# Attention and factored convolution on 8 cores: one maximum, one join and one weight split moved to later steps

## The chip, the cores and the metric

The kernel runs on all 8 cores of one Trainium2 chip; each core works on one of the 8 images and nothing is exchanged between cores. The metric is the device time of the slowest core, in microseconds (us), as the median over several executions. Engines are named as in the profile: PE (TensorE), DVE (VectorE), ACT (ScalarE), POOL (GpSimd) and SP (SyncE, here the engine that issues DMAs).

## What is computed

```python
x = x + attention(group_norm(x), query_proj, key_proj, value_proj, out_proj)
x = x + conv3x3(group_norm(x), weight) + bias
# attention: tokens n = 1024 pixels, 8 heads h of width 64, one set of keys and values for all heads
attn = softmax(einsum('bnhk,bmk->bnhm', q, k), axis=-1)
o    = einsum('bnhm,bmv->bnhv', attn, v)
# convolution: its weight is a product of three factors
weight = einsum('pqhw,op,qi->oihw', core_tensor, last_factor, first_factor)
```

`x` is (8, 512, 32, 32) in float32.

## The kernel before

Every large product is made in three passes over a high and a low part of each operand, so each tensor that PE reads exists twice (`ph`/`pl`, `v1`/`v2`, `qa`/`qb`, `w3h`/`w3l`). The work of a core is: the first group norm, keys, values and the first queries (a "head" of about 31 us), then a long attention loop, then the output projection, the second norm and the convolution.

The attention loop goes over 16 **subunits** s (a head with one half of the tokens), each cut into 4 **steps** k of 256 keys; g = 4s + k counts the steps. I write low(g) for "the low part of step g". In step g:

- PE makes the scores of step g, four products (`st<-qa,ka` at line 930 and `st<-qb,kb` at line 937, twice). The very first `qb` product of a subunit waits for the semaphore `max_row`: row 64 of `qb` holds the negated maxima of that subunit's queries, so that the subtraction of the softmax is part of the product.
- ACT makes the exponential twice, `pf` (full, line 752) and `ph` (high, line 755). DVE makes `pl = pf - ph` for the first half (line 1277 in the function `low`, semaphore `low_dve`), POOL for the second half (line 587, `low_pool`).
- PE makes the outputs of step g - 2 in two halves of three products (lines 952, 953, 956). The third, on `pl`, waits for `low_dve` in the first half and `low_pool` in the second.

The maxima come from **ring** products: for each subunit there are eight products `ring<-ka,qa` (line 919, numbered n = 0 to 7) into two banks in turn. DVE takes the maximum over each (`reduce_max`, line 1349). A ring product needs the bank that was read two products ago, so it waits for `max_read`. When all eight are read, `join_max` (line 1356) makes the 4 final columns, and SP copies them by a small DMA into row 64 of `qb` (line 402). `ahead_tiles(s, k)` is the hand-made table of which ring products stand in step (s, k); both PE and DVE follow it. Where `ahead_early` holds, the first of them stands right behind the scores on PE, and ahead of low(g - 1) on DVE.

POOL has small jobs beside its half of `pl`: among them the split of the last factor's weights into `w3h` (line 534) and `w3l` (line 536), which are first read at the far end of the kernel. They are made from `last_raw`, which shares its room with `onorm`, written on POOL in step (2, 1) at the earliest.

All orders are written by hand; each engine works through its own list in that order, and semaphores join them.

Of the kernel before, what the change touches and what calls it, by code (L numbers as in the profile page):

```python
# [16 lines left out]
def build_program(nc, x, kvq_w, query_w, out_w, first_w, core_w, last_w, bias_w, out):  # L17


    _, C, HGT, WID = x.shape  # L20
    N = HGT * WID
    CT = C // P
# [12 lines left out]
    SUBS = 2 * UNITS  # L35
# [26 lines left out]
    QUERY_WEIGHTS_SCALED_AT, QUERY_WEIGHTS_HIGH_AT, QUERY_WEIGHTS_LOW_AT = (  # L62
        {(0, 2): 1, (1, 0): 2}, {(0, 3): 1, (1, 1): 2}, {(1, 0): 1, (1, 3): 2})
    UNIT_ORDER = [(0, 0), (0, 1)] + [(p, 0) for p in range(1, PAIRS)] + [(p, 1) for p in range(1, PAIRS)]
    LAST_WEIGHTS_AT = (0, 1)


    RESULTS = HALVES * CT
# [14 lines left out]
    with ctx:  # L83
# [145 lines left out]

        def ahead_tiles(s, k):  # L230

            if s == 0 and k < 2:
                return [(1, n) for n in ((2, 3, 4), (5, 6))[k]]
            if k == 3:
                return [(s + 2, n) for n in (0, 1) if s + 2 < SUBS]
            return [(s + 1, n) for n in ((2, 3), (4, 5, 6), (7,))[k] if s + 1 < SUBS]

        def ahead_early(s, k):

            return not (k == 3 and s % 2 == 0)  # L240
# [9 lines left out]
        def max_tile(s, n):  # L250

            return (n % QT, n // QT) if s == 0 else (n // 2, n % 2)
# [21 lines left out]
        def ring_bank(item):  # L274
            if item[:2] == ("max", 0):
                return first_max_bank[item[2] % 3]
            if item == ("queries", 2):
                return ob[:, 1, :]
            return ring[:, place[item] % 2, :]
# [19 lines left out]
        def unit_slot(t, u):  # L299

            pair, j = unit_at(u)
            return t[:, pair, half(j)]
# [10 lines left out]
        def max_rows(s):  # L313
            return 16 * (s + max(0, s - BROKEN))
# [14 lines left out]
        def piece(n):  # L329
            return n // HALVES, half(n % HALVES)  # L330
# [142 lines left out]
        def _(pool):  # L473
# [105 lines left out]
            for g in range(G):  # L579
# [4 lines left out]
                if g >= 2:  # L584
# [3 lines left out]
                                   ph[:, g % 2, cols].bitcast(F32), ALU.subtract).then_inc(low_pool, 1)  # L588
                if step == LAST_WEIGHTS_AT:
                    pool.wait_ge(last_loaded, 16)  # L590
# [684 lines left out]
        def _(dve):  # L1275
# [3 lines left out]
            def statistics(norm, n):  # L1279
                c, j = n // HALVES, n % HALVES  # L1280
                dve.bn_stats(norm.stats[:, c, 2 * j:2 * j + 2, :].rearrange("p a b -> p (a b)"),  # L1281
                             x1[:, c, half(j)]).then_inc(norm.stat_done, 1)
# [15 lines left out]
            def variance(norm, c, bank):  # L1298
                dve.wait_ge(norm.var_made, c + 1)
                dve.tensor_reduce(norm.vsum[:, c:c + 1], bank[:, 0:PARTS + 1], AX.X, ALU.add).then_inc(norm.vsum_done, 1)  # L1300
# [28 lines left out]
            def queries_low(u):  # L1329
                dve.wait_ge(q_hi, u)  # L1330

                dve.wait_ge(q_lo, u - 1)
                if u > 2:

                    dve.wait_ge(ql_spread, (u - 2) * 32)
                lo(tokens(qs[:, u % 2, 1, :]), pixels(ring_bank(("queries", u))), tokens(qs[:, u % 2, 0, :]), q_lo)
# [6 lines left out]
            def reduce_max(s, n):  # L1343
                item = ("max", s, n)
                dve.wait_ge(ring_made, made[item])
                if n == 0 and s >= 1:
                    dve.wait_ge(max_done, s)
                t, j = max_tile(s, n)
                dve.tensor_reduce(nmax2[:, t, j:j + 1], ring_bank(item), AX.X, ALU.max,  # L1349
                                  negate=True).then_inc(max_read, 1)  # L1350

            def join_max(s):
                dve.wait_ge(max_read, 2 * QT * (s + 1))
                if s >= 2:
                    dve.wait_ge(max_row, max_rows(s - 1))
                dve.tensor_reduce(nmax[:, s % 2, :], nmax2[:], AX.X, ALU.min).then_inc(max_done, 1)

            def low(g):

                dve.wait_ge(exp_full, g + 1)  # L1360
                dve.wait_ge(exp_hi, g + 1)
                if g >= 2:
                    dve.wait_ge(av_made, g - 1)
                lo(pl[:, g % 2, 0:HALF], pf[:, g % 2, 0:HALF], ph[:, g % 2, 0:HALF], low_dve)
# [44 lines left out]
            def finished_low(c):  # L1409
                scaled_low(n2, c, w1l[:, c, :], first_raw[:, c, :], w1h[:, c, :])  # L1410
                centred_low(n2, c)

            def late_reciprocal(i):
                dve.wait_ge(late_sums, i + 1)
                dve.reciprocal(rect[:, i, :], sums_bank[:, :, 0]).then_inc(rec_done, 1)
                dve.wait_ge(rec_done, BROKEN + i + 1)
                dve.tensor_copy(rect_wide[i], rect[:, i, :].rearrange("p (t n) -> p t n", n=1).to_broadcast([P, QT, KD])
                                ).then_inc(late_rec_wide, 1)

            def late_normalised(i):  # L1420
                dve.wait_ge(late_rec_spread, i + 1)
                for a in range(2):
                    mm = dve.tensor_tensor(onorm_late[a * KD:(a + 1) * KD, i * BLK:(i + 1) * BLK],
                                           osum[0:KD, i, a * BLK:(a + 1) * BLK], rec_bank[i][:, a * BLK:(a + 1) * BLK],
                                           ALU.mult)
                mm.then_inc(late_norm, 1)

            def late_low(i):
                dve.wait_ge(o_hi, UNITS + i)
                dve.tensor_tensor(late_slot(otl, i), onorm_late[:, i * BLK:(i + 1) * BLK],  # L1430
                                  late_slot(oth, i).bitcast(F32), ALU.subtract).then_inc(o_lo, 1)

            for s in range(SUBS + 1):
                for k in range(STEPS):
                    g = s * STEPS + k
                    ahead = ahead_tiles(s, k)
                    if ahead and ahead_early(s, k):
                        reduce_max(*ahead.pop(0))
                    if s + 1 < SUBS and k == 2:
                        join_max(s + 1)  # L1440
                    if 1 <= g <= G:
                        low(g - 1)
                    if k == 3 and 1 <= s <= BROKEN:
                        t = s - 1
                        dve.wait_ge(sums_turned, (t + 1) * 16)
                        if t >= 2:
                            dve.wait_ge(rec_stored, (t - 1) * 16)
                        dve.reciprocal(rect[:, t % 2, :], sumt[:, t % 2, :]).then_inc(rec_done, 1)
                    for item in ahead:
                        reduce_max(*item)  # L1450
                    if (s, k) == (0, 1):
                        queries_low(2)
                    if (s, k) in QUERIES_AT:
                        queries_low(QUERIES_AT[s, k])
                    if (k == (1 if s == SUBS - 4 else 2) and s >= 4 and s % 2 == 0 and s < SUBS) or (s, k) == (SUBS - 1, 3):
                        u = (s - 4) // 2 if s < SUBS - 1 else UNITS - 2
                        dve.wait_ge(o_hi, u + 1)
                        dve.tensor_tensor(unit_slot(otl, u), onorm[:], unit_slot(oth, u).bitcast(F32), ALU.subtract  # L1458
                                          ).then_inc(o_lo, 1)
                    if (s, k) == (SUBS - 1, 2):  # L1460
                        late_reciprocal(0)
                    if (s, k) == (SUBS, 0):
                        late_normalised(0)
                        late_low(0)
                    if (s, k) in PROJECT_AT:

                        n = PROJECT_AT[s, k]
                        c, cols = piece(n)
                        dve.wait_ge(ring_made, made["project", n])
                        dve.tensor_tensor(x1[:, c, cols], ring_bank(("project", n)), x1[:, c, cols], ALU.add  # L1470
                                          ).then_inc(x1_done, 1)
                    if (s, k) in STATS_AT:
                        n = STATS_AT[s, k]
                        dve.wait_ge(x1_done, n + 1)
                        statistics(n2, n)
                    if (s, k) in SPREAD_AT:
                        mean_and_spread(n2, SPREAD_AT[s, k], ring_bank(("mean", SPREAD_AT[s, k])))
                    if (s, k) in GVAR_AT:
                        variance(n2, GVAR_AT[s, k], ring_bank(("var", GVAR_AT[s, k])))
                    if (s, k) in FINISHED_LOW_AT:  # L1480
                        finished_low(FINISHED_LOW_AT[s, k])
# [145 lines left out]
```

## Time and profile before

| | |
|---|---|
| median of 3 executions | 279.91 us (279.68 to 280.89) |
| the profiled execution | 279.75 us, span 278.0 us on core 5, the slowest |
| the other cores | 276.9 to 277.8 us |
| PE busy | 269.5 us (97%) |
| DVE, ACT, POOL busy | 76%, 64%, 63% |
| granted TensorE clock | 0.996 to 1.000 of 2.4 GHz on every core |

Device time is 1.75 us more than the span, which begins with the first instruction. A PE row of the timeline starts when its product starts and lasts longer than the distance to the next one, since products overlap: it is the distance between two starts that shows the rate, and a distance above the usual one that shows a wait. "x2" in a row is two instructions merged, with their time from the first start to the last end.

### The profile page before, as it was taken

How to read it: one execution, taken by the hardware profiler on the slowest of the kernel's cores; microseconds unless marked ns; L12 is line 12 of the kernel's file. 1: busy time of each engine (PE TensorE's matmuls, PEld its weight loads, DVE VectorE, ACT ScalarE, POOL GpSimd, SP SyncE). 2: the span in 40 equal slices, each digit the busy share in tenths (PEclk: the TensorE clock that was granted, in tenths of full speed). 3: DMA queues.
4: the chain of work that ended last, by engine and by line, in shares of the span. 5: the costliest groups of instructions: out<-in, count | busy, mean ns of one | idle time of the engine just before them, and what ended most of it. 6: DMA issues, size and time to landing. Idle time of an engine off the chain costs nothing.

```text
span 278.0 us, 3693 instructions; the slowest of 8 cores (276.9 to 278.0 us)
## 1 busy us (share of the span) xinstructions
PE 269.5 (97%) x1188; PEld 220.8 (79%) x1188; DVE 211.3 (76%) x348; ACT 177.0 (64%) x226; POOL 174.3 (63%) x154
## 2 busy tenths in 40 slices
PE   6999989999999999999999999999999999998994
PEld 4877768888788888888888888888888887776892
DVE  1578798998868867895898599587667695878774
ACT  2568677967757666786776677574456488423651
POOL 6675387779967974764666376747363389704433
PEclk9999999999999999999999999999999999999999
DMA  6940400041204105020512221050100100000007
GB/s 192 307 152 2 105 10 1 4 108 25 57 16 119 57 1 132 4 57 1 133 7 55 68 65 23 1 133 1 21 1 3 16 1 21 0 0 0 5 36 266
DMA packets 14723, 15.34 MB, mean 55 GB/s; under 512 B 8048, under 2 KB 8304, under 8 KB 14704
## 3 DMA queue, kind: packets, MB, share of 16 engines
q1 hardware_dynamic: 14560, 14.85, 21.4%
q8 instruction: 9, 0.15, 0.3%
q10 hardware_dynamic: 144, 0.26, 0.2%
q14 instruction: 10, 0.08, 0.1%
HBM read 7.41 MB, written 2.13 MB: 34 GB/s over the span
## 4 chain that ended last, share of the span: by engine, by line
PE 92%; DVE 4%; DMA 2%; issue 1%; ACT 0%; SPq 0%; DVEq 0%
PE ob L956 11%; PE st L930 11%; PE st L937 10%; PE ob L952 10%; PE ob L953 10%; PE ring L919 10%; PE ring L294 4%; PE ring L295 4%; PE ring L296 4%; PE st L996 2%; DMA x<-x 2%; DVE nmax L1349 1%; PE st L294 1%; DVE pl L1277 1%; PE st L296 1%
## 5 line engine op out<-in xcount | busy, mean ns | idle before, releaser
L587 POOL TENSOR_TENSOR pl<-pf,ph 128x512 fp32r<-128x512 f32 x64 | 85.1, 1332 | 59.7 <-ACT ph L755 55.9
L1349 DVE TENSOR_REDUCE nmax<-ring 128x1 f32<-128x512 f32 x120 | 80.1, 683 | 20.1 <-PE ring L919 19.0
L755 ACT ACTIVATE ph<-st 128x1024 fp32r<-128x1024 f32 x64 | 65.7, 1026 | 32.7 <-PE ob L956 32.7
L752 ACT ACTIVATE pf<-st 128x1024 f32<-128x1024 f32 x64 | 65.8, 1028 | 20.8 <-PE st L937 12.8
L1277 DVE TENSOR_TENSOR pl<-pf,ph 128x512 fp32r<-128x512 f32 x64 | 67.6, 1059 | 0.7 <-issue 0.6
L956 PE MATMUL ob<-pl,v 128*128 128x512 f32 x128 | 50.6, 396 | 0.5 <-DVE pl L1277 0.5
L930 PE MATMUL st<-qa,ka 128*128 128x512 f32 x128 | 51.0, 399 | 0.0
L937 PE MATMUL st<-qb,kb 65*128 65x512 f32 x128 | 50.9, 397 | 0.0
L952 PE MATMUL ob<-ph,v 128*128 128x512 f32 x128 | 50.6, 395 | 0.0
L953 PE MATMUL ob<-ph,v 128*128 128x512 f32 x128 | 50.2, 392 | 0.0
L919 PE MATMUL ring<-ka,qa 128*128 128x512 f32 x120 | 48.5, 407 | 0.6 <-DVE nmax L1349 0.6
L919 PEld LDWEIGHTS ring<-ka,qa 128*128 128x128 f32 x120 | 35.1, 294 | 7.3 <-DVE nmax L1349 2.4
L956 PEld LDWEIGHTS ob<-pl,v 128*128 128x128 f32 x128 | 24.0, 188 | 7.1 <-DVE pl L1277 1.6
L953 PEld LDWEIGHTS ob<-ph,v 128*128 128x128 f32 x128 | 24.1, 188 | 5.5
L937 PEld LDWEIGHTS st<-qb,kb 65*128 65x128 f32 x128 | 24.2, 189 | 5.2
L930 PEld LDWEIGHTS st<-qa,ka 128*128 128x128 f32 x128 | 24.3, 190 | 3.9
L548 POOL TENSOR_TENSOR onorm<-osum,rbc 64x512 f32<-64x512 f32 x14 | 22.0, 1574 | 7.3 <-DVE otl L1458 6.6
L952 PEld LDWEIGHTS ob<-ph,v 128*128 128x128 f32 x128 | 24.3, 190 | 2.5
L1281 DVE BATCH_NORM_STATS2 n_stats<-x 128x6 f32<-128x512 f32 x16 | 10.9, 688 | 5.0 <-DMA x<-x 4.9
L996 PE MATMUL st<-v 128*128 128x512 f32 x24 | 10.9, 594 | 1.8 <-POOL v L475 1.8
L664 ACT ACTIVATE xh<-x,n_gm 128x512 fp32r<-128x512 f32 x16 | 10.8, 711 | 2.8 <-DVE n_gm L1287 2.8
L1277 DVE TENSOR_TENSOR qs<-ring,qs 128x512 fp32r<-128x512 f32 x5 | 3.5, 691 | 11.3 <-ACT qs L659 11.3
(265 smaller groups left out, 389.4 us busy)
## 6 DMA issues: line engine op xcount, KB each, us to landing
qa<-qs SPq DMA_DIRECT2D x28, 128.0 KB, 3.1
qb<-qs SPq DMA_DIRECT2D x14, 128.0 KB, 2.4
rbc<-bounce SPq DMA_DIRECT2D x14, 128.0 KB, 3.2
out<-x SPq DMA_DIRECT2D x7, 256.0 KB, 2.3
x<-x SPq DMA_DIRECT2D x3, 512.0 KB, 6.5
wo_raw<-out_w SPq DMA_DIRECT2D x4, 256.0 KB, 3.5
wo_raw<-query_w SPq DMA_DIRECT2D x1, 768.0 KB, 9.7
core_raw<-core_w SPq DMA_DIRECT2D x1, 576.0 KB, 11.7
```

The source lines that it names most:

```text
L548: pool.tensor_tensor(onorm[rows, :], osum[0:64, t % 2, :], rbc[0:64, t % 2, :], ALU.mult).then_inc(o_norm, 1)
L587: pool.tensor_tensor(pl[:, g % 2, cols], pf[:, g % 2, cols], ph[:, g % 2, cols].bitcast(F32), ALU.subtract).then_inc(low_pool, 1)
L752: act.activation(pf[:, g % 2, :], scores, ACT.Exp).then_inc(exp_full, 1)
L755: act.activation(ph[:, g % 2, :], scores, ACT.Exp).then_inc(exp_hi, 1)
L919: pe.matmul(ring_bank(item), max_queries(s, t), ka[:, half(j)], start=True, stop=True).then_inc(ring_made, 1)
L930: pe.matmul(bank, ka[:, m * P:(m + 1) * P], sub_queries(qa, slice(0, P), s), start=True, stop=False)
L937: mm = pe.matmul(bank, kb[0:65, m * P:(m + 1) * P], sub_queries(qb, slice(0, KD + 1), s), start=False, stop=True)
L952: pe.matmul(bank, v1[:, m, :], ph[:, g % 2, cols], start=(m == 0), stop=False)
L953: pe.matmul(bank, v2[:, m, :], ph[:, g % 2, cols], start=False, stop=False)
L956: mm = pe.matmul(bank, v1[:, m, :], pl[:, g % 2, cols], start=False, stop=(m == MT - 1))
L1277: return dve.tensor_tensor(dst, full, high.bitcast(F32), ALU.subtract).then_inc(s, 1)
L1349: dve.tensor_reduce(nmax2[:, t, j:j + 1], ring_bank(item), AX.X, ALU.max, negate=True).then_inc(max_read, 1)
```

## The change

```diff
-    LAST_WEIGHTS_AT = (0, 1)
+    LAST_WEIGHTS_AT = (1, 2)
...
-            if s == 0 and k < 2:
-                return [(1, n) for n in ((2, 3, 4), (5, 6))[k]]
+            if s == 0 and k < 3:
+                return [(1, n) for n in ((2, 3, 4), (5,), (6, 7))[k]]
...
-                    if s + 1 < SUBS and k == 2:
+                    if 1 <= s < SUBS - 1 and k == 2:
                         join_max(s + 1)
                     if 1 <= g <= G:
                         low(g - 1)
...
                     for item in ahead:
                         reduce_max(*item)
+                    if (s, k) == (0, 2):
+                        join_max(1)
```

Three things change, all in the first two subunits. Ring product 6 of subunit 1 moves from step (0, 1) to step (0, 2), on PE and with its reduction on DVE. The join of subunit 1's maxima stands behind low(1) and behind both reductions of step (0, 2), where it stood ahead of low(1). And POOL makes `w3h` and `w3l` in step (1, 2), not (0, 1). ACT's and SP's lists are the same as before.

On PE the first place is step (0, 1): three ring products (4, 5 and 6 of subunit 1) stood ahead of the scores of step 2.

```order
 L930 MATMUL st<-qa,ka 128x512
 L937 MATMUL st<-qb,kb 128x512
-L919 MATMUL ring<-ka,qa 128x512 [waits max_read] x3
+L919 MATMUL ring<-ka,qa 128x512 [waits max_read] x2
 L930 MATMUL st<-qa,ka 128x512 [waits exp_hi]
 L937 MATMUL st<-qb,kb 128x512
```

Two remain, so the scores of step 2 come one product sooner. The second place on PE is step (0, 2), between the two halves of the outputs of step 0.

```order
 L953 MATMUL ob<-ph,v 128x512
 L956 MATMUL ob<-pl,v 128x512 [waits low_dve]
+L919 MATMUL ring<-ka,qa 128x512 [waits max_read]
 L952 MATMUL ob<-ph,v 128x512
 L953 MATMUL ob<-ph,v 128x512
```

Here ring product 7 now stands; product 6 has taken its old place right behind the scores. On DVE, steps (0, 1) to (0, 3): `pl<-pf,ph` is low(0), low(1) and low(2) in turn, `qs<-ob,qs` the low part of the third query tile.

```order
 L1349 TENSOR_REDUCE nmax<-ring 128x1 [waits ring_made] x5
 L1277 TENSOR_TENSOR pl<-pf,ph 128x512 [waits exp_hi,exp_full]
-L1349 TENSOR_REDUCE nmax<-ring 128x1 [waits ring_made]
 L1277 TENSOR_TENSOR qs<-ob,qs 128x512 [waits q_lo,q_hi]
 L1349 TENSOR_REDUCE nmax<-ring 128x1 [waits ring_made]
+L1277 TENSOR_TENSOR pl<-pf,ph 128x512 [waits exp_hi,exp_full]
+L1349 TENSOR_REDUCE nmax<-ring 128x1 [waits ring_made]
 L1356 TENSOR_REDUCE nmax<-nmax 128x4 [waits max_read]
-L1277 TENSOR_TENSOR pl<-pf,ph 128x512 [waits exp_hi,exp_full]
 L1277 TENSOR_TENSOR pl<-pf,ph 128x512 [waits av_made,exp_hi,exp_full]
```

Of the two reductions and the join that stood ahead of low(1), one reduction and the join are now behind it. On POOL, steps (1, 0) to (1, 3): the split of the last factor's weights now stands behind low(6).

```order
 L524 TENSOR_TENSOR wql<-wo_raw,wqh 128x512 [waits wq_hi]
-L587 TENSOR_TENSOR pl<-pf,ph 128x512 [waits av_made,exp_hi,exp_full] x3
+L587 TENSOR_TENSOR pl<-pf,ph 128x512 [waits av_made,exp_hi,exp_full] x2
+L534 TENSOR_SCALAR w3h<-onorm 128x512 [waits last_loaded]
+L536 TENSOR_TENSOR w3l<-onorm,w3h 128x512 [waits last_hi]
+L587 TENSOR_TENSOR pl<-pf,ph 128x512 [waits av_made,exp_hi,exp_full]
 L524 TENSOR_TENSOR wql<-wo_raw,wqh 128x512 [waits wq_hi]
 L587 TENSOR_TENSOR pl<-pf,ph 128x512 [waits av_made,exp_hi,exp_full] x2
```

Low(7) on POOL and what follows it stand behind two more instructions; low(2), in the first subunit, stands behind two fewer.

## Rows read from the trace of the kernel before

**Rows 1.** The page: its head line, and the chain that ended last, by engine.

```profile
span 278.0 us, 3693 instructions; the slowest of 8 cores (276.9 to 278.0 us)
...
PE 92%; DVE 4%; DMA 2%; issue 1%; ACT 0%; SPq 0%; DVEq 0%
```

**Rows 2.** Timeline of PE: start, us, engine, line, operation [idle before <-releaser].

```profile
34.77 0.63 PE L919 MATMUL ring<-ka,qa 128*128 128x512 f32 x2
35.95 0.62 PE L919 MATMUL ring<-ka,qa 128*128 128x512 f32 x1 [0.55 <-DVE nmax L1349]
36.41 0.40 PE L930 MATMUL st<-qa,ka 128*128 128x512 f32 x1
...
40.13 0.40 PE L953 MATMUL ob<-ph,v 128*128 128x512 f32 x1
40.98 0.50 PE L956 MATMUL ob<-pl,v 128*128 128x512 f32 x1 [0.46 <-DVE pl L1277]
41.32 0.40 PE L919 MATMUL ring<-ka,qa 128*128 128x512 f32 x1
...
42.70 0.40 PE L937 MATMUL st<-qb,kb 65*128 65x512 f32 x1
42.94 0.40 PE L930 MATMUL st<-qa,ka 128*128 128x512 f32 x1
```

**Rows 3.** Timeline of DVE, steps (0, 1) to (0, 3).

```profile
35.21 1.29 DVE L1349 TENSOR_REDUCE nmax<-ring 128x1 f32<-128x512 f32 x2 [0.48 <-PE ring L919]
36.53 0.69 DVE L1277 TENSOR_TENSOR pl<-pf,ph 128x512 fp32r<-128x512 f32 x1
...
37.74 0.68 DVE L1277 TENSOR_TENSOR qs<-ob,qs 128x512 fp32r<-128x512 f32 x1
38.34 0.68 DVE L1349 TENSOR_REDUCE nmax<-ring 128x1 f32<-128x512 f32 x1
39.05 0.16 DVE L1356 TENSOR_REDUCE nmax<-nmax 128x4 fp32r<-128x8 f32 x1
39.13 1.79 DVE L1277 TENSOR_TENSOR pl<-pf,ph 128x512 fp32r<-128x512 f32 x1
```

**Rows 4.** Timeline of POOL, steps (0, 1) and (0, 2).

```profile
38.39 0.61 POOL L534 TENSOR_SCALAR w3h<-onorm 128x512 fp32r<-128x512 f32 x1
39.08 1.30 POOL L536 TENSOR_TENSOR w3l<-onorm,w3h 128x512 fp32r<-128x512 f32 x1
40.34 1.74 POOL L587 TENSOR_TENSOR pl<-pf,ph 128x512 fp32r<-128x512 f32 x1
```

**Rows 5.** Timeline of ACT: the high exponential of step 0.

```profile
34.12 1.02 ACT L755 ACTIVATE ph<-st 128x1024 fp32r<-128x1024 f32 x1
```

**Rows 6.** The row of maxima: its DMA issue for subunit 1, and line 402's landings.

```profile
39.24 0.51 SPq L402 DMA_DIRECT2D qb<-nmax  x1
...
DMA to landing us min/median/max: 1.9/1.9/2.3
```

**Rows 7.** Timeline of DVE, steps (2, 0) and (2, 1).

```profile
55.70 1.21 DVE L1277 TENSOR_TENSOR pl<-pf,ph 128x512 fp32r<-128x512 f32 x1
...
58.47 1.40 DVE L1277 TENSOR_TENSOR pl<-pf,ph 128x512 fp32r<-128x512 f32 x1
59.80 2.11 DVE L1349 TENSOR_REDUCE nmax<-ring 128x1 f32<-128x512 f32 x3
```

**Rows 8.** Timeline of POOL, steps (1, 2) to (2, 1).

```profile
52.34 1.29 POOL L587 TENSOR_TENSOR pl<-pf,ph 128x512 fp32r<-128x512 f32 x1 [0.62 <-ACT ph L755]
...
56.33 1.74 POOL L524 TENSOR_TENSOR wql<-wo_raw,wqh 128x512 fp32r<-128x512 f32 x1
58.04 1.29 POOL L587 TENSOR_TENSOR pl<-pf,ph 128x512 fp32r<-128x512 f32 x1
```

**Rows 9.** Timeline of PE, step (2, 2).

```profile
60.53 0.65 PE L919 MATMUL ring<-ka,qa 128*128 128x512 f32 x1
61.01 0.40 PE L952 MATMUL ob<-ph,v 128*128 128x512 f32 x1
```

## The prediction, made before the changed kernel ran

> **What bounds the kernel now.** I read the page first. The chain that ended last is 92% PE [rows 1], so a change pays only where it takes idle time off PE, and costs only where it puts some there. Then I read PE's timeline through the first subunits, looking at the distance between starts. The usual one is 0.23 us, as from 42.70 to 42.94 [rows 2]; anything above it is a wait. Up to step (1, 0) there are two large ones.
>
> The first is at ring product 6 of subunit 1. The two products in the merged row start at 34.77 and 0.23 later, at 35.00; product 6 starts at 35.95. It waited for the reduction of product 4, the first of the two that DVE began at 35.21 [rows 2, 3]. Lost: 0.95 - 0.23 = 0.72, and the next start is another 0.46 away, 0.23 more than usual, because this product's weights could be loaded only after the wait. In all 0.95 us.
>
> The second is at the third product of the outputs of step 1: from 40.13 to 40.98 is 0.85, so 0.62 lost, and from 40.98 to 41.32 another 0.11 for the restart [rows 2]. In all 0.73 us. Its releaser is DVE's low(1), which began at 39.13 and took 1.79 [rows 3].
>
> Why it took so long is seen by laying the two timelines side by side. Low(0) took 0.69 on DVE. Low(1) began at 39.13, just after POOL began `w3l` at 39.08; `w3l` ended at 40.38 and low(1) at 40.92, 0.54 later. And POOL's next, at 40.34, took 1.74 where the same operation alone takes 1.29 [rows 3, 4, 8]. So a DVE subtraction of two SBUF tensors that begins under a POOL instruction ends about 0.55 after it, and the next POOL instruction is some 0.44 longer. The two later pairs agree: DVE 58.47 + 1.40 = 59.87 is 0.54 after POOL's 58.04 + 1.29 = 59.33; and POOL's 1.74 at 56.33 lies behind such a meeting with DVE's subtraction at 55.70 [rows 7, 8]. The query subtraction at 37.74, with one input in PSUM, kept its 0.68 [rows 3]. The Trainium skill, "SBUF — State Buffer", section on the two separate sides, says the same: DVE with two SBUF inputs and GpSimd share a port pair under an exclusive lock held for the whole instruction. By that rule, the trace agrees; the numbers here are the trace's.
>
> **The change, part by part.** All times below are on the profile of before.
>
> *Ring product 6 leaves step (0, 1).* PE goes from product 5 (35.00) to the scores of step 2, which need `ph` of step 0: 34.12 + 1.02 = 35.14 [rows 5]. So they start at 35.23, without a wait. Product 6 follows them, four starts later at 36.16, when the reduction of product 4 (about 35.87) is over. The 0.95 us are gone.
>
> *What is late next.* The outputs of step 0 now come sooner: their third product would start at 35.23 + 7 x 0.23 = 36.86. It needs DVE's low(0), 36.53 + 0.69 = 37.22 [rows 3], which nothing in the change moves. It starts at 37.26: 0.40 of waiting, and 0.11 for the restart. Added: 0.51.
>
> *Low(1) on DVE.* Its list is now: low(0) 36.53, the query subtraction 37.14, reduction of product 6 37.74, low(1) 38.34 (starts are 0.60 apart, as 37.74 and 38.34 are now). POOL's split is no longer there; its half of step 1 ends as `w3h` starts, 38.39, and its half of step 2 can't begin before `ph` of step 2, some 39.7. So low(1) takes about 0.69 and ends by 39.03. PE asks for it at: 37.26, then 0.34, then 10 starts of 0.23, 39.9. No wait: the 0.73 are gone.
>
> *The join.* Reduction of product 7 at 38.94, ended at 39.62, join at 39.65 instead of 39.05, 0.60 later. Its DMA was issued 0.19 after the join's start (39.05, 39.24) and lands 1.9 after issue, 2.3 at most [rows 3, 6]: 39.84 + 1.9 = 41.74, seen by PE at perhaps 41.85. On PE the second product of the scores of step 4 would start at 39.93 + 7 x 0.23 = 41.56. It waits 0.29, and 0.11 for the restart. Added: 0.40, with bounds of 0.2 (seen at once, no restart) and 0.8 (the 2.3 landing). Behind it on PE stands everything. In the kernel before this row had 1.5 us to spare.
>
> Sum for the first subunit: -0.95 - 0.73 + 0.51 + 0.40 = **-0.77 us**; or by the starts themselves, the third product of the scores of step 4 moves from 42.94 to 41.85 + 0.34 = 42.19, 0.75 earlier. DVE, ACT and POOL hang on PE and on each other from there and move with it; the SP queue has the same order, and all its waits are for these engines.
>
> *The split in step (1, 2).* I keep before's clock, as if nothing had moved. POOL's low(6) ends at 52.34 + 1.29 = 53.63. `w3h` is under DVE's low(6) at that moment: 0.61 + 0.44, to 54.65. `w3l` 0.08 later, 1.30, to 56.02. DVE's low(7) begins at 55.70, under `w3l`, and ends at 56.57; it ended at 56.91. POOL's low(7) then 55.98 to 57.72 (1.74), the query weights 57.68 to 58.97, where DVE's low(8), at 58.47, begins under them and ends at 59.52, where it ended at 59.87. POOL's low(8) 58.93 to 60.67, and its low(9) starts there, where it started for ACT's sake anyway at 60.65. PE asks for none of these POOL halves before 59.0 and 62.1. So 2.35 us of work more on POOL cost PE nothing; they lie in the gaps in which POOL waited for ACT.
>
> There is even a gain to be had: the next wait on PE is ring product 7 of step (2, 2) at 60.53, for a reduction that stood behind low(8) [rows 7, 9]; from 60.53 to 61.01 are 0.48, 0.25 of it the restart. With low(8) 0.35 earlier that goes. I book **-0.25**; bounds 0 and -0.6, since the small waits that repeat in later subunits may come or go with it.
>
> Total -1.0. Against the profiled execution's 279.75, which lies 0.16 under the median of 279.91: 278.75 to 278.9. I say **278.8 us**. What a measurement of this kernel can tell from no change is about 0.5%, 1.4 us.
>
> **The rivals.**
>
> *Larger gain, 278.0.* The row lands in time and all of the later small waits near 60, 64 and 72 us go: -0.75 - 0.11 - 0.9. For it: each is a matter of 0.1 to 0.3 us. Against: the join is 0.60 later by plain order, and new small waits may come in where old ones go.
>
> *The row of maxima is what is waited for, 279.2.* The landing takes 2.3, or the join slips behind a slower reduction; nothing is gained at 60.5. -0.95 - 0.73 + 0.51 + 0.8 - 0.1 = -0.5. For it: no slack is left by my own sum. Against: line 402's median landing is 1.9.
>
> *The split costs PE more than the first subunit gives, 280.4, slower.* It turns on where DVE's low(7) falls. If it begins after 56.02, when `w3l` is over and POOL's low(7) has the lock, it ends at 57.72 + 0.55 = 58.27, 1.36 later than before; the reduction behind it is 1.36 later, and low(8) falls under POOL's low(8) and ends near 61.2, so that ring product 7 starts near 61.9 and not 60.53. That is +1.4 on a sum of -0.77, and 279.75 becomes 280.4. The margin is 56.02 - 55.70 = 0.32 us. If `w3h` isn't lengthened, low(7) ends at 57.4 and low(8) at 60.4, which costs 0.5 and gives 279.3.
>
> **How the numbers follow.** Forecast (-0.7 to -1.4): 0.52. Larger gain: 0.18. The row, or the half-sized loss on the split: 0.18. Slower: 0.12. The range runs from 278.0 to 280.2: outside lie the slower case and the part of the larger gain beyond 278.0 (0.08), two in ten together. Faster by over 0.5% (under 278.5) is the larger gain and a part of the forecast: 0.26. Slower by over 0.5% (over 281.3) would need the collision to repeat: 0.05. Within 0.5%: 0.69.
>
> **What the profile after would show.** PE: scores of step 2 at 35.2, a wait of 0.4 at the third product of step 0 for DVE, none for low(1), and a wait of about 0.3 for a DMA at the second product of step 4's scores, near 41.9. DVE: low(1) of 0.69 near 38.3, the join near 39.65. POOL: `w3h` near 53 and low(8) of 1.7, no PE row waiting for `low_pool`. Wrong would be a PE wait over 0.5 near 41.9, or one over 0.3 between 56 and 63.

## The result, and the profile after

The changed kernel takes 0.9967 of the time of the kernel before, with a 95% interval of 0.9951 to 0.9983, from 21 executions of each: 0.9 us less (0.5 to 1.4). One more of each kernel (302.5 and 307.6 us) ran with cores at a lower granted clock and is left out. The medians with it are 279.93 us, and 280.50 for the kernel before in the same series; 0.9967 of the 279.91 in the table of the kernel before is 279.0. The profiled execution took 279.43 us, with a span of 277.7 us on core 6. The medians leave a spread of several tenths of a us, since the slowest of eight cores counts and the scores of step 0 start anywhere from 30.0 to 32.7 us (all profiled kernels and cores); the first norm ahead of them waits for `x` to land. So I use a second measure as well: the **lead**, how much sooner than in the kernel before the scores of a later step start, counted on each core from the scores of step 0, as the median of the 8 cores of the profiled execution. It agrees from core to core within a few hundredths up to step 8, and no longer behind it.

PE's timeline after, core 6; it answers to [rows 2]:

```profile
34.79 0.64 PE L919 MATMUL ring<-ka,qa 128*128 128x512 f32 x2
35.26 0.45 PE L930 MATMUL st<-qa,ka 128*128 128x512 f32 x1
35.55 0.40 PE L937 MATMUL st<-qb,kb 65*128 65x512 f32 x1
...
36.72 0.39 PE L953 MATMUL ob<-ph,v 128*128 128x512 f32 x1
37.29 0.51 PE L956 MATMUL ob<-pl,v 128*128 128x512 f32 x1 [0.19 <-DVE pl L1277]
37.64 0.40 PE L919 MATMUL ring<-ka,qa 128*128 128x512 f32 x1
...
39.74 0.39 PE L953 MATMUL ob<-ph,v 128*128 128x512 f32 x1
39.97 0.40 PE L956 MATMUL ob<-pl,v 128*128 128x512 f32 x1
...
41.37 0.40 PE L930 MATMUL st<-qa,ka 128*128 128x512 f32 x1
41.91 0.47 PE L937 MATMUL st<-qb,kb 65*128 65x512 f32 x1
42.22 0.40 PE L930 MATMUL st<-qa,ka 128*128 128x512 f32 x1
```

The two waits of before are gone: the scores of step 2 start 0.24 after the second ring product, and the third product of step 1's outputs stands at 39.97 without a gap. Two smaller ones are there instead. At 37.29 the distance is 0.57 and the next 0.35, so 0.46 lost, to low(0). At 41.91 it is 0.54 and 0.31, so 0.39 lost, at the product that waits for the row of maxima. DVE's timeline, the answer to [rows 3], shows why:

```profile
36.55 0.69 DVE L1277 TENSOR_TENSOR pl<-pf,ph 128x512 fp32r<-128x512 f32 x1
...
38.36 0.68 DVE L1277 TENSOR_TENSOR pl<-pf,ph 128x512 fp32r<-128x512 f32 x1
38.95 0.69 DVE L1349 TENSOR_REDUCE nmax<-ring 128x1 f32<-128x512 f32 x1
39.68 0.16 DVE L1356 TENSOR_REDUCE nmax<-nmax 128x4 fp32r<-128x8 f32 x1
```

Low(1) at 38.36 takes 0.68, not 1.79; the join stands at 39.68.

Later it reads less well. POOL's timeline from step (1, 2) on, for [rows 4] and [rows 8]:

```profile
51.85 1.30 POOL L587 TENSOR_TENSOR pl<-pf,ph 128x512 fp32r<-128x512 f32 x1 [0.96 <-ACT ph L755]
53.12 1.06 POOL L534 TENSOR_SCALAR w3h<-onorm 128x512 fp32r<-128x512 f32 x1
54.27 1.29 POOL L536 TENSOR_TENSOR w3l<-onorm,w3h 128x512 fp32r<-128x512 f32 x1
55.51 1.74 POOL L587 TENSOR_TENSOR pl<-pf,ph 128x512 fp32r<-128x512 f32 x1
57.22 1.29 POOL L524 TENSOR_TENSOR wql<-wo_raw,wqh 128x512 fp32r<-128x512 f32 x1
```

DVE's low(8) and the reductions behind it ([rows 7] before), and PE at ring product 7 of steps (2, 2) and (3, 2) ([rows 9]):

```profile
57.64 1.42 DVE L1277 TENSOR_TENSOR pl<-pf,ph 128x512 fp32r<-128x512 f32 x1
58.98 2.09 DVE L1349 TENSOR_REDUCE nmax<-ring 128x1 f32<-128x512 f32 x3
```

```profile
59.39 0.40 PE L937 MATMUL st<-qb,kb 65*128 65x512 f32 x1
59.71 0.62 PE L919 MATMUL ring<-ka,qa 128*128 128x512 f32 x1
60.18 0.39 PE L952 MATMUL ob<-ph,v 128*128 128x512 f32 x1
...
70.86 0.40 PE L937 MATMUL st<-qb,kb 65*128 65x512 f32 x1
71.56 0.62 PE L919 MATMUL ring<-ka,qa 128*128 128x512 f32 x1 [0.30 <-DVE nmax L1349]
```

Low(8) still takes 1.42, where 1.40 was before, and the wait at 59.71 has not gone (0.32 and 0.47 where 0.23 is usual, 0.33 lost, as before). The one that stood at 63.9 us has (0.2 us); the one at 71.56 is larger (0.70 to the product ahead of it, where before it was 0.37). Summed, the lead is 0.86 us at step 8, 1.07 at step 12, 0.76 at step 20, and 0.73 at the last product.

These are medians. From step 12 on the cores part: the lead at step 20 is 0.71 to 0.87 us on six of them, 0.63 on core 0 and 0.11 on core 3. Cores 1, 2 and 5 have the late wait where core 6 has it, in step (3, 2); the others lose time in step (3, 0), and three of them (3, 4 and 7) at the row of maxima of subunit 3. PE of core 3:

```profile
63.23 0.40 PE L930 MATMUL st<-qa,ka 128*128 128x512 f32 x1
64.16 0.47 PE L937 MATMUL st<-qb,kb 65*128 65x512 f32 x1 [0.53 <-DMA qb<-nmax]
```

0.93 between the two starts, so 0.70 lost. This row landed 4.0 us after its issue on core 3, and 2.0 to 3.4 on the others; in the kernel before the row of subunit 3 took 2.1 to 2.9. The median of 1.9 in [rows 6], taken over one core, doesn't show it. The DMA engines of core 3 were busy for 59.5% of the stretch from 60.0 to 64.5 us with other transfers; that these held the row up is likely, and no run shows it.

### The profile page after: what moved, and what is told of

Same layout as the page of the kernel before. It is cut to its first block, busy times and chain, and to the rows that moved or that the text cites. A ratio compares the mean times of both kernels' runs of the same rounds, so it can differ in the third digit from the quotient of the medians.

```text
span 277.7 us, 3693 instructions; the slowest of 8 cores (275.8 to 277.7 us)
## 1 busy us (share of the span) xinstructions
PE 268.2 (97%) x1188; PEld 219.1 (79%) x1188; DVE 209.5 (75%) x348; ACT 176.7 (64%) x226; POOL 175.0 (63%) x154
## 4 chain that ended last, share of the span: by engine, by line
PE 87%; DVE 5%; DMA 4%; issue 1%; SPq 1%; ACT 0%; DVEq 0%
PE st L937 10%; PE st L930 10%; PE ob L952 10%; PE ob L956 10%; PE ob L953 10%; PE ring L919 10%; PE ring L294 4%; PE ring L295 4%; PE ring L296 4%; DMA x<-x 4%; DVE pl L1277 1%; DVE nmax L1349 1%; PE st L294 1%; DMA qb<-nmax 1%; PE st L296 1%
## 5 line engine op out<-in xcount | busy, mean ns | idle before, releaser
L587 POOL TENSOR_TENSOR pl<-pf,ph 128x512 fp32r<-128x512 f32 x64 | 86.1, 1349 | 58.2 <-ACT ph L755 57.2
L1277 DVE TENSOR_TENSOR pl<-pf,ph 128x512 fp32r<-128x512 f32 x64 | 65.8, 1029 | 1.6 <-ACT ph L755 0.8
L996 PE MATMUL st<-v 128*128 128x512 f32 x24 | 9.4, 513 | 2.8 <-POOL v L475 1.8
```

Of the source, the lines that this page charges most:

```text
L587: pool.tensor_tensor(pl[:, g % 2, cols], pf[:, g % 2, cols], ph[:, g % 2, cols].bitcast(F32), ALU.subtract).then_inc(low_pool, 1)
L1277: return dve.tensor_tensor(dst, full, high.bitcast(F32), ALU.subtract).then_inc(s, 1)
```

## The experiments

All leads in one table, medians of the 8 cores, in us over the kernel before (negative: later). "Time" is the ratio to the kernel before with its 95% interval.

| kernel | step 5 | step 8 | step 12 | step 20 | last product | time |
|---|---|---|---|---|---|---|
| changed | 0.86 | 0.86 | 1.07 | 0.76 | 0.73 | 0.9967 (0.9951 to 0.9983) |
| e1 ring only | 0.87 | 0.39 | 0.41 | 0.39 | 0.39 | 0.9985 (0.9970 to 0.9999) |
| e2 split only | 0.81 | 0.80 | 0.99 | 0.67 | 0.69 | 0.9989 (0.9974 to 1.0004) |
| e3 join early | 1.19 | 1.18 | 1.39 | 1.10 | 1.13 | 0.9971 (0.9950 to 0.9992) |
| e5 low(0) sooner | 0.36 | 0.37 | 0.58 | 0.29 | 0.31 | 0.9984 (0.9966 to 1.0002) |
| e6 = e3, split (1, 3) | 1.19 | 1.19 | 1.52 | 1.42 | 1.43 | 0.9971 (0.9943 to 0.9999) |
| e7 = e3, split (2, 0) | 1.19 | 1.17 | 1.38 | 1.62 | 1.61 | 0.9973 (0.9953 to 0.9993) |
| e8 split twice | 0.85 | 0.85 | -0.17 | 0.07 | 0.04 | 0.9987 (0.9964 to 1.0010) |
| e9 filler | 0.84 | 0.84 | 1.36 | 1.09 | 1.07 | 0.9952 (0.9935 to 0.9969) |
| e10 = e7, filler | 1.18 | 1.18 | 1.39 | 1.62 | 1.62 | 0.9960 (0.9935 to 0.9984) |

The ratios can't tell neighbours in this table apart; the leads can, up to step 8 on every core. At step 20 single cores lie far off the median (0.39 on core 5 of e7, 0.50 on core 7 of e6, 0.25 on core 6 of e2), so there it tells what most cores do. The span averaged over all cores and executions goes with the leads: 277.5 to 277.7 us for the kernel before (in three series), 276.9 for the changed one, 277.2, 276.9 and 276.5 for e1, e2 and e3, 276.3 for e7 and e10.

**e1: ring and join alone.** It is the changed kernel with the split put back. Is the gain from the earlier scores or from the split being away?

```diff
-    LAST_WEIGHTS_AT = (1, 2)
+    LAST_WEIGHTS_AT = (0, 1)
```

> Only the ring product and the join move; the split of the last factor's weights stays in step (0, 1). Measure: the time from the scores of step 0 to those of step 8, 21.66 us in the kernel before and 20.81 in the changed one, 0.86 less. Theory A (each half of the change alone suffices): DVE's low(1) starts near 38.35, a little before POOL's w3h, takes 0.69, and the waits for low(0) (0.5) and for the row of maxima (0.4) are there as in the changed kernel, so the step-8 lead is 0.7 to 0.9 us. Rival B (the two parts add up): the ring part is worth 0.95 - 0.51 - 0.40 = 0.04 us and low(1) stays long, so the lead is 0 to 0.2 us.

The additive rival falls: at step 5 the lead is that of the changed kernel, since low(1) now starts before `w3h` does (37.01 and 37.05 on the slowest core) and takes 0.68. But theory A's 0.7 to 0.9 at step 8 is missed too. POOL is late by the split instead, DVE's subtractions fall under its instructions, and PE pays at step (1, 2). PE of e1, core 4:

```profile
46.89 0.40 PE L937 MATMUL st<-qb,kb 65*128 65x512 f32 x1
47.36 0.62 PE L919 MATMUL ring<-ka,qa 128*128 128x512 f32 x1
47.82 0.39 PE L952 MATMUL ob<-ph,v 128*128 128x512 f32 x1
```

and DVE of e1, core 4:

```profile
45.16 1.55 DVE L1277 TENSOR_TENSOR pl<-pf,ph 128x512 fp32r<-128x512 f32 x1
46.63 2.08 DVE L1349 TENSOR_REDUCE nmax<-ring 128x1 f32<-128x512 f32 x3
```

POOL's low(4) ran there from 44.86 to 46.15. DVE's low(4), begun under it, took 1.55 (0.99 in the changed kernel) and ended 0.56 after it, the reduction behind it came late, and the ring product lost 0.24 + 0.23 us.

**e2: the split alone.** It is the kernel before with only this line changed.

```diff
-    LAST_WEIGHTS_AT = (0, 1)
+    LAST_WEIGHTS_AT = (1, 2)
```

> Only the split moves, to step (1, 2). Theory A: low(1) starts at 39.13 with POOL idle and takes 0.69, so the wait of 0.73 us at the third product of the outputs of step 1 goes, and nothing new comes: the row of maxima is issued at 39.24 as before. The wait of 0.95 at ring product 6 stays. Step-8 lead over the kernel before 0.7 to 0.75 us, within 0.15 us of the changed kernel, so that the ring part adds next to nothing. Rival B (the gain comes from the earlier scores): lead under 0.4 us.

As theory A had it, a little more: 0.80, which is the 0.73 of the second wait and a small restart near 43.7 us that went with it. The wait at ring product 6 stays. So of the changed kernel's 0.86, the ring and join part adds 0.06; all but 0.1 of its 0.95 us is spent on the waits for low(0) (0.46) and for the row (0.39).

**e3: the join ahead of low(1).** The edit to the changed kernel is on DVE alone, in step (0, 2).

```diff
+                    if (s, k) == (0, 2):
+                        reduce_max(*ahead.pop(0))
+                        join_max(1)
                     if 1 <= g <= G:
                         low(g - 1)
...
-                    if (s, k) == (0, 2):
-                        join_max(1)
```

> The changed kernel, but on DVE both reductions of step (0, 2) and the join stand ahead of low(1), as the join did in the kernel before. Theory: the wait near 41.9 is for the row of maxima alone. With the join 0.6 us earlier the row lands near 41.2, before PE asks at 41.6, so that wait (0.30 + 0.08) goes; low(1) ends near 39.8, just before PE asks at 39.97. Step-8 lead over the kernel before 1.2 to 1.25 us (changed kernel 0.86). Rival: PE waits there for something else that moves with low(1) or the queries' low part: lead stays 0.86, or low(1) is now late and takes the 0.38 back.

PE of e3, core 0, at the scores of step 4:

```profile
40.60 0.43 PE L956 MATMUL ob<-pl,v 128*128 128x512 f32 x1
40.87 0.40 PE L919 MATMUL ring<-ka,qa 128*128 128x512 f32 x1
...
42.03 0.40 PE L930 MATMUL st<-qa,ka 128*128 128x512 f32 x1
42.26 0.40 PE L937 MATMUL st<-qb,kb 65*128 65x512 f32 x1
```

The wait at the `qb` product is gone (0.23 where 0.54 was), so it was the row of maxima's. Low(1) is just in time: 0.04 us are lost at 40.60. The lead grows by 0.32 at step 8, to 1.18, just short of the 1.2 that I gave as the least.

**e5: low(0) ahead of a reduction.** Again an edit to the changed kernel.

```diff
-                    if ahead and ahead_early(s, k):
+                    if ahead and ahead_early(s, k) and (s, k) != (0, 1):
                         reduce_max(*ahead.pop(0))
```

> The changed kernel, but on DVE low(0) stands ahead of the reduction of ring product 5. It could start at 35.85 and, undisturbed, end at 36.5, before PE asks at 36.95, and the wait of 0.46 us there would go (lead 1.3 us). If the port is locked for a whole instruction: POOL's low(0) runs from 35.30 to 36.59, so DVE's starts at 35.85, is held, and ends near 37.13, 0.1 sooner than in the changed kernel; the wait shrinks by 0.1 only and the reductions behind come no sooner. Lead then 0.85 to 0.97 us, and DVE's row for low(0) reads 1.25 to 1.3 us and not 0.69.

The row of DVE, core 2, and PE there:

```profile
35.46 1.19 DVE L1277 TENSOR_TENSOR pl<-pf,ph 128x512 fp32r<-128x512 f32 x1
36.57 0.68 DVE L1349 TENSOR_REDUCE nmax<-ring 128x1 f32<-128x512 f32 x1
```

```profile
36.23 0.39 PE L953 MATMUL ob<-ph,v 128*128 128x512 f32 x1
36.70 0.50 PE L956 MATMUL ob<-pl,v 128*128 128x512 f32 x1
37.30 0.63 PE L919 MATMUL ring<-ka,qa 128*128 128x512 f32 x1
37.77 0.40 PE L952 MATMUL ob<-ph,v 128*128 128x512 f32 x1
```

Low(0) took 1.19 and not 0.69, and ended at 36.65, 0.56 after POOL's low(0) (34.81 + 1.28 = 36.09). Here PE's wait did shrink by the 0.1 that I named. The Trainium skill, "SBUF — State Buffer", section on the two separate sides, has DVE and GpSimd hold their shared ports for a whole instruction; by that rule, the trace agrees. But I missed the lead, 0.37 for 0.85 to 0.97: the reduction that low(0) was put ahead of now begins at 36.57, and ring product 7, which needs its bank, waits for it (0.60 and 0.47).

**e6 and e7: the split elsewhere.** Both are e3 with `LAST_WEIGHTS_AT` at (1, 3) and at (2, 0).

> e3_join_early with the split of the last factor's weights in step (1, 3). Measure: how much sooner than in the kernel before the scores of later steps start, counted from the scores of step 0; in e3_join_early 1.18 us at step 8 and 1.10 at step 20 and after. Theory A (the small waits from 57 to 72 us depend only on which POOL instruction DVE's low parts fall under): DVE's low(8) then begins under w3l and ends some 0.5 sooner, so the wait of 0.33 at ring product 7 of step (2, 2) goes: lead 1.2 to 1.5 at step 12. POOL's low(8) ends near 61.0 on the changed kernel's clock, 0.3 before PE asks for it. Rival B (2.35 us more on POOL in a step with other jobs is too much): PE waits for low_pool near 61 us and the lead falls under 1.0.

> e3_join_early with the split in step (2, 0). Theory A: low(7) and low(8) on POOL are back where they were in the kernel before, so the wait of 0.33 near 59 stays; low(9) on POOL comes 1.2 later but still 2 us ahead of PE, DVE's low(9) falls under it and not under the normalisation, and the wait of 0.2 near 63 is gone: lead 1.1 to 1.4 us from step 12 on. Rival B: the normalisation, behind low(9), comes late and something of the third subunit waits for it: lead under 1.0 from step 20 on.

The small waits follow the place. In e6 the one at ring product 7 of step (2, 2) is gone, as expected, one of 0.17 us came for it in step (2, 3), and the lead at step 12, 1.52, is a little above what I gave; in e7 the first stays, and on seven of the eight cores those behind it nearly vanish. PE lost nothing to POOL directly in e7. Its lead at step 12, 1.38, is within the 1.1 to 1.4 that I gave; the 1.62 at step 20 is above it.

**e8: the split made twice.** It is the changed kernel with the two instructions repeated in step (1, 2); PE and the normalisation wait for the second.

```diff
                     split(w3h[:], w3l[:], last_raw, last_hi, last_lo, 1)
+                    pool.wait_ge(last_lo, 1)
+                    split(w3h[:], w3l[:], last_raw, last_hi, last_lo, 2)
```

> The changed kernel with the split of the last factor's weights made twice in step (1, 2), some 2.4 us more on POOL. It measures the cover of the moved split. In the changed kernel POOL's low(7) ends at 57.25 and PE's third product of that half stands at 58.2, so 0.95 us are in hand. Theory A: the second split uses them up; POOL's low(7) ends near 59.8, PE waits 1.6 us for low_pool there, and the lead over the kernel before falls from 0.76 to about -0.9 us: slower than the kernel before by 0.3%. Rival B (POOL has slack enough in its idle times, 37% of the span): lead stays over 0.4.

PE of e8, core 1 (line 958 there is line 956 of the others):

```profile
57.81 0.40 PE L955 MATMUL ob<-ph,v 128*128 128x512 f32 x1
59.49 0.50 PE L958 MATMUL ob<-pl,v 128*128 128x512 f32 x1 [1.28 <-POOL pl L587]
59.83 0.40 PE L921 MATMUL ring<-ka,qa 128*128 128x512 f32 x1
```

The wait is there and of the forecast size: 1.68 - 0.23 + 0.11 = 1.56 us. So the cover of the moved split is less than one more split. What I missed is what follows: with PE held, the waits at 59.7 and 71.6 don't arise, and 0.78 of the 1.56 us come back by step 20. The lead ends at 0.04, not at -0.9.

**e9 and e10: two empty instructions.** Comparing the kernels showed one thing that set them apart. POOL starts low(6) 0.46 to 0.48 us after ACT's `ph` ends, in every kernel whose split stands behind low(6) (the changed one, e2, e3, e5, e6, e7, e8, on all 8 cores), and 0.13 after it in the kernel before and in e1. That is 0.35 us of POOL that my sum did not have. e9 is the changed kernel, e10 is e7, each with this ahead of the split's own line:

```diff
+                if step == (0, 1):
+                    pool.memset(filler[:, 0:1], 0.0).then_inc(filled, 1)
+                    pool.wait_ge(filled, 1)
+                    pool.memset(filler[:, 1:2], 0.0).then_inc(filled, 1)
```

> The changed kernel with two very small memsets (128x1 each) and a wait on POOL in step (0, 1), where the split stood: POOL's list has the same length up to low(6) as in the kernel before. In every kernel whose split stands behind low(6), POOL starts low(6) 0.48 us after ACT's ph of that step ends, and 0.13 where it stands ahead. Theory A (the delay hangs on how many instructions POOL's list has up to there): the lag returns to 0.13, DVE's low(8) ends some 0.35 sooner, and the wait of 0.33 at ring product 7 of step (2, 2) goes, as the prediction had booked; lead over the kernel before 1.1 to 1.3 us at step 12, where the changed kernel has 1.07. Rival B (it hangs on the phase between DVE and POOL): lag stays 0.48, lead 1.0 to 1.1.

> e7_join_split_2_0 (join early, split in step (2, 0)) with the same two small memsets. Theory A: POOL's low(6) again 0.35 sooner. The wait near 59 us in that kernel is for a reduction behind DVE's low(8), which falls under POOL's low(8), and that hangs on the wql instruction lengthened ahead of it; so it stays or shrinks by up to 0.3. Lead at step 20 and after between 1.5 and 1.9 us, against 1.62 without them. Rival B: lag stays 0.48 and the lead is 1.6 within 0.1.

POOL of e9, core 1 (lines are 2 higher):

```profile
51.11 1.29 POOL L589 TENSOR_TENSOR pl<-pf,ph 128x512 fp32r<-128x512 f32 x1 [0.62 <-ACT ph L761]
52.38 1.05 POOL L536 TENSOR_SCALAR w3h<-onorm 128x512 fp32r<-128x512 f32 x1
53.52 1.29 POOL L538 TENSOR_TENSOR w3l<-onorm,w3h 128x512 fp32r<-128x512 f32 x1
54.77 1.74 POOL L589 TENSOR_TENSOR pl<-pf,ph 128x512 fp32r<-128x512 f32 x1
56.47 1.29 POOL L526 TENSOR_TENSOR wql<-wo_raw,wqh 128x512 fp32r<-128x512 f32 x1
```

DVE of e9, core 1:

```profile
54.47 0.89 DVE L1283 TENSOR_TENSOR pl<-pf,ph 128x512 fp32r<-128x512 f32 x1
...
57.24 1.07 DVE L1283 TENSOR_TENSOR pl<-pf,ph 128x512 fp32r<-128x512 f32 x1
```

PE of e9, core 1, at ring product 7 of step (2, 2):

```profile
58.99 0.40 PE L943 MATMUL st<-qb,kb 65*128 65x512 f32 x1
59.23 0.40 PE L925 MATMUL ring<-ka,qa 128*128 128x512 f32 x1
59.47 0.40 PE L958 MATMUL ob<-ph,v 128*128 128x512 f32 x1
```

Theory A holds: the lag is 0.13 again on all cores, low(8) takes 1.07 and not 1.42, the ring product has no wait, and the lead at step 12 is 1.36 against 1.07 (I had given 1.1 to 1.3). The time, 0.9952, is the lowest of the table, but its interval overlaps the changed kernel's. In e10 the lag goes too, but low(8) there falls under POOL's low(8) as before, and the lead stays at 1.62, within the 1.5 to 1.9 that I gave.

## Why the prediction was right where it was, and where it was not

**The first subunit** came out term by term. The waits of 0.95 and 0.73 went (PE after; e2 shows the second alone). The wait for low(0) was 0.46 where I had 0.51, the one for the row 0.39 where I had 0.40, and e3 shows that it is the row's: with the join early it goes. The sum was -0.77; the lead is 0.86. The difference is mostly 0.11 at a ring product near 43.4, which waited for a reduction behind the slow low(2); I had seen it and left it out of the sum.

**"POOL's low(6) ends at 53.63"** is the step that failed, and with it the booked -0.25. On before's clock I moved everything by the same amount, and POOL's low(6) did not follow: with two instructions fewer in POOL's list ahead of it, it starts 0.35 late. So `w3h` and `w3l` were 0.35 late, low(7) and the query weights too, and DVE's low(8) ended where it had ended, not 0.35 sooner. With two fillers (e9) the step comes out as written: low(8) 0.35 sooner, no wait at product 7. That settles it between the two theories of e9: it hangs on what stands in POOL's list ahead of low(6), and not on the phase between DVE and POOL. What in the engine makes the difference is open (last section).

**The small waits behind it** I had only as bounds of 0 and -0.6. At the median they came to -0.21 at step 12 and +0.31 after it. On cores 5 and 6 the loss is DVE's low(12), which starts just after POOL's and takes 1.78 and 1.79, where it took 1.47 in the kernel before; on core 3 it is the late row of subunit 3, which my sum did not have at all. Net +0.10, outside those bounds on the loss side. So of my 1.0 us the leads show 0.76 at step 20: a first subunit that gave a tenth more, and a second part that gave nothing. That the measured time fell by 0.92, close to 1.0, is in part luck, and its interval (0.5 to 1.4) holds either.

**The sign of being wrong.** I had named a PE wait over 0.3 between 56 and 63 us. The one at 59.71 is 0.09 by itself and 0.33 with its restart, the whole of the wait that I had booked as gone.

**The rivals.** The larger gain did not come; e7 and e10 show that it was there to be had, with the join and the split elsewhere. The row of maxima of subunit 1 was waited for, at the median landing; that of subunit 3 landed later, and PE started 0.70, 0.26 and 0.10 us late for it on cores 3, 4 and 7. The slower case, 280.4, needed low(7) to fall behind `w3l`; it fell under it (54.89 to 56.11 on DVE, `w3l` to 55.56). e8 measures what the cover is worth: a second split makes PE wait 1.56 us for POOL.

**What the change is.** Moving the split alone gives 0.69 us at the end, moving the ring product and the join alone 0.39, both together 0.73. They remove the same wait in two ways.

## What to carry to other kernels

Two edits that remove the same wait don't add up: try each alone before both are kept, and ask of each what is late next. Where DVE and POOL both subtract from SBUF, what counts is which POOL instruction a DVE one falls under: in e1 the wait left step (0, 3), and 0.47 us of it came back at step (1, 2). When the time's own spread hides a few tenths of a us, the distance between two PE rows of the same step, taken on all eight cores, tells them. Look at each core and not at the median alone: here one core lost 0.70 us to a DMA that the slowest core's profile shows nothing of.

## What the runs showed of the hardware

Two more instructions in POOL's list, or two fewer, made 0.35 us of difference at low(6), and it goes along with where an instruction fetch falls. The DMA view of single short stretches shows the fetches (queue 14, one packet of 0.01 MB). In the kernel before there is one between 50.3 and 51.3 us, while POOL runs low(5) and then waits for `ph`:

```profile
q14 instruction: 1, 0.01, 2.6%
```

In the changed kernel there is none from 50.3 to 52.2, and this one between 52.3 and 52.7, behind the start of the late low(6):

```profile
q14 instruction: 1, 0.01, 7.4%
```

In e9 and e10 it is again just behind low(5)'s start, and the lag is gone; in all kernels with the lag it is 0.6 to 0.9 us behind low(6)'s start. That queue 14 brings POOL's code is seen from e2, where only POOL's list differs from the kernel before: its fetch has moved as well, to just behind 52.3 us, with low(6) at 51.73. The Trainium skill, "Runtime: NRT & Kernel Launch", section on instruction fetch mechanics, says that a sequencer fetches its code in blocks by its own queue, mostly hidden. Here it cost nothing where POOL waited anyway. That the 0.35 us are the change of block is an inference from this coincidence, and in the kernels with the lag the fetch itself starts only after the late low(6) has begun; what was shown is that two more instructions in the list remove them.
